# Mask added in the row maximum, FFN weights prepared by ScalarE, and half of one batch's output norm on VectorE

### What does this kernel compute?

```python
q, k, v = x @ wq, x @ wk, x @ wv                  # q, k: rope on the first 64 of 128 columns
s = (q @ k.T) * D ** -1 - 1e30 * mask             # mask: key after query
x = layernorm(x + (softmax(s) @ v) @ wo)
bw = mean(abs(w), axis=1, keepdims=True) * sign(w)         # of w1 and w2
h = gelu(x @ bw1.T + b1, approximate=False)
out = layernorm(x + h @ bw2.T + b2)
```

### Which lines change?

- The mask matmul goes. The row maximum, a reduction before, becomes one operation of VectorE that adds a row of mask values (zeros, with the causal triangle in its last 128 columns) to the scores, multiplies by -1, writes the result over the scores and takes its minimum; the exponential then has a scale of -1.
- Signs, mean magnitudes and the copies of the transposed signs of the FFN's weights are made by ScalarE.
- The copy of the projections by ScalarE takes only the columns that aren't turned, half of them; the sum of the turned ones no longer waits for it, and for the first batch VectorE does that sum.
- Tiles 2, 3, 6 and 7 of the seventh batch's output norm go from ScalarE to VectorE.
- Three more warming matmuls on zeros stand behind the first projections, and the orders of all engines are new (only pieces of them are shown).

```diff
...
-        ident_bf = sb("ident_bf", [P, P], BF16)
-        mask_bf = sb("mask_bf", [P, P], BF16)
+        mask_row = sb("mask_row", [P, T], BF16)
...
             def store(c):
                 sp.wait_ge(s_y, c + 1)
+                if c == LAST - 1:
+                    sp.wait_ge(s_y_half, 1)
                 sp.dma_start(out[c].rearrange("(n p) d -> p n d", p=P), res2[c % 2][:, :, :]).then_inc(s_stored[c % 2], 16)
...
-            pool.affine_select(out=mask_bf[:, :], in_=mask_bf[:, :], compare_op=ALU.is_ge, fill=MASKED,
+
+            diagonal = mask_row[:, T - P:T]
+            pool.affine_select(out=diagonal, in_=diagonal, compare_op=ALU.is_ge, fill=MASKED,
                                base=0, pattern=[[-1, P]], channel_multiplier=1).then_inc(s_const, 1)
 
...
             def rotation_sum(h, c):
-                pool.wait_ge(s_tok[h], c + 1)
+                pool.wait_ge(s_rot_mul[h], c + 1)
+                if c > 0:
+                    pool.wait_ge(s_qkT[2 * h + 1], c)
                 four = tok[:, TG * h:TG * (h + 1), :].rearrange("p n (j d) -> p n j d", d=D)
                 pool.tensor_tensor(four[:, :, :, 0:ROT], rot_cos[:, h, :, :, :], rot_sin[:, h, :, :, :],
...
-                    diagonal = hi == last
                     for n, (qp, kp) in enumerate(parts):
                         ins = pe.matmul(dst[:, lo:hi], qp[:, 0, me], kp[:, 1, lo - first:hi - first],
-                                        start=n == 0, stop=n == 2 and not diagonal)
-                    if diagonal:
-                        ins = pe.matmul(dst[:, hi - P:hi], ident_bf[:, :], mask_bf[:, :], start=False, stop=True)
+                                        start=n == 0, stop=n == 2)
                 ins.then_inc(s_score[r], 1)
 
...
             def turn_qk(n, c):
 
                 pe.wait_ge(s_rot_add[n // 2], c + 1)
+                pe.wait_ge(s_tok[n // 2], c + 1)
...
                 act.activation(prob[r % 3][:, 0:(r + 1) * P], pair_of["score", r, c][:, slice(*columns(r))], ACT.Exp,
-                               bias=negmax[:, r:r + 1], accum_out=rowsum[:, r:r + 1]).then_inc(s_exp[r], 1)
+                               scale=-1.0, bias=negmax[:, r:r + 1], accum_out=rowsum[:, r:r + 1]).then_inc(s_exp[r], 1)
+
+            def setup_signs():
+                act.wait_ge(s_ffn_in, 16 * 4)
+                act.activation(sgn1, w1_sb, ACT.Sign).then_inc(s_signs, 1)
+                act.activation(sgn2, w2_sb, ACT.Sign).then_inc(s_signs, 1)
+
+            def setup_magnitudes():
+
+                act.wait_ge(s_ffn_in, 16 * 4)
+                for f in range(NF):
+                    act.activation(magnitude[:, 0, f * D:(f + 1) * D], w1_sb[:, f, :], ACT.Abs, scale=1.0 / D,
+                                   accum_out=alpha1[:, f:f + 1])
+                act.activation(magnitude[:, 1, :], w2_sb, ACT.Abs, scale=1.0 / H, accum_out=alpha2[:, 0:1]).then_inc(s_sums, 1)
+
+            def setup_weights():
+                act.wait_ge(s_signs_pe, 1)
+                act.activation(sgn1T[:, :, :].rearrange("p f m -> p (f m)"), bank_of["sgn", 0, 0][:, :], ACT.Copy)
+                act.wait_ge(s_signs_pe, 2)
+                act.wait_ge(s_sums, 2)
+                act.activation(sgn2T[:, :, :].rearrange("p f m -> p (f m)"), bank_of["sgn", 1, 0][:, :], ACT.Copy
+                               ).then_inc(s_weights, 1)
...
-                act.activation(tok[:, TG * h:TG * (h + 1), :].rearrange("p n c -> p (n c)"), pair_of["qk", h, c][:, :],
+                act.activation(tok[:, TG * h:TG * (h + 1), :].rearrange("p n (j d) -> p n j d", d=D)[:, :, :, ROT:D],
+                               pair_of["qk", h, c][:, :].rearrange("p (n j d) -> p n j d", j=2, d=D)[:, :, :, ROT:D],
                                ACT.Copy).then_inc(s_tok[h], 1)
...
-                elif t == NT - 1:
+                elif t == (5 if c == LAST - 1 else NT - 1) and c < LAST:
                     ins.then_inc(s_y, 1)
...
             tok_copy(1, 0)
+            setup_signs()
             qkT_high(0, 0)
             qkT_high(1, 0)
             xT_high(0, 1)
+            xT_high(1, 1)
             qkT_high(2, 0)
-            xT_high(1, 1)
             exponentials(0, 0)
             exponentials(1, 0)
             exponentials(2, 0)
             qkT_high(3, 0)
+            setup_magnitudes()
+            tok_copy(0, 1)
             exponentials(3, 0)
-            tok_copy(0, 1)
-            tok_copy(1, 1)
...
             y_half(0, B - 1)
             second_norm(0, B - 2)
             second_norm(1, B - 2)
-            second_norm(2, B - 2)
-            second_norm(3, B - 2)
-            y_half(1, B - 1)
             second_norm(4, B - 2)
             second_norm(5, B - 2)
-            second_norm(6, B - 2)
-            second_norm(7, B - 2)
+            y_half(1, B - 1)
             second_norm(0, B - 1)
             second_norm(1, B - 1)
             second_norm(4, B - 1)
@@ -1402,33 +1422,14 @@
                 dve.wait_ge(s_prep_pe, 2)
                 dve.tensor_copy(wvo[:, :], bank_of["wvo", 0, 0][:, P:P + D]).then_inc(s_prep, 1)
...
-            def setup_signs():
-                dve.wait_ge(s_ffn_in, 16 * 4)
-                dve.tensor_scalar(neg1, w1_sb, 0.0, None, ALU.is_lt).then_inc(s_sums, 1)
-                dve.tensor_scalar(neg2, w2_sb, 0.0, None, ALU.is_lt).then_inc(s_sums, 1)
-                dve.wait_ge(s_sums, 3)
-                dve.scalar_tensor_tensor(sgn1, w1_sb, 0.0, neg1, ALU.is_gt, ALU.subtract).then_inc(s_prep, 1)
-                dve.scalar_tensor_tensor(sgn2, w2_sb, 0.0, neg2, ALU.is_gt, ALU.subtract).then_inc(s_prep, 1)
-
-            def setup_magnitudes():
-                dve.tensor_reduce(sum1[:, :], w1_sb, axis=AX.X, op=ALU.add,
-                                  apply_absolute_value=True).then_inc(s_sums, 1)
-                dve.tensor_reduce(sum2[:, :], w2_sb, axis=AX.X, op=ALU.add,
-                                  apply_absolute_value=True).then_inc(s_sums, 1)
-
-            def setup_weights():
-                dve.wait_ge(s_prep_pe, 3)
-                dve.tensor_copy(sgn1T[:, :, :].rearrange("p f m -> p (f m)"), bank_of["sgn", 0, 0][:, :])
-                dve.wait_ge(s_sums, 5)
-                dve.tensor_scalar(alpha1[:, :], sum1[:, :], 1.0 / D, None, ALU.mult)
-                dve.tensor_scalar(alpha2[:, :], sum2[:, :], 1.0 / H, None, ALU.mult)
-                dve.wait_ge(s_prep_pe, 4)
-                dve.tensor_copy(sgn2T[:, :, :].rearrange("p f m -> p (f m)"), bank_of["sgn", 1, 0][:, :]).then_inc(s_weights, 1)
-
             def row_max(r, c):
                 dve.wait_ge(s_score[r], c + 1)
-                dve.tensor_reduce(negmax[:, r:r + 1], pair_of["score", r, c][:, slice(*columns(r))], axis=AX.X, op=ALU.max,
-                                  negate=True).then_inc(s_max[r], 1)
+                if r == 0 and c == 0:
+                    dve.wait_ge(s_const, 5)
+                mine = pair_of["score", r, c][:, slice(*columns(r))]
+
+                dve.tensor_tensor_reduce(mine, mine, mask_row[:, T - (r + 1) * P:T], -1.0, -MASKED, ALU.add, ALU.min,
+                                         negmax[:, r:r + 1]).then_inc(s_max[r], 1)
...
             def second_norm(t, c):
-                if t % TG == 2:
+                if c < LAST and t == 2:
+                    dve.wait_ge(s_ln2, LN2_STEPS * (c + 1))
+                if c == LAST and t % TG == 2:
                     dve.wait_ge(s_ln2, LN2_STEPS * c + 5 * (1 + t // TG))
                 ins = dve.tensor_scalar(res2[c % 2][:, t, :], res2[c % 2][:, t, :], ln2[:, 7, t:t + 1], ln2[:, 6, t:t + 1],
                                         ALU.mult, ALU.add)
-                if t % TG == 3:
+                if c == LAST and t % TG == 3:
                     ins.then_inc(s_y_dve, 1)
+                if c < LAST and t == NT - 1:
+                    ins.then_inc(s_y_half, 1)
 
             def x1T_low(h, c):
...
+            def first_rotation_sum(h):
+                dve.wait_ge(s_rot_mul[h], 1)
+                four = tok[:, TG * h:TG * (h + 1), :].rearrange("p n (j d) -> p n j d", d=D)
+                dve.tensor_tensor(four[:, :, :, 0:ROT], rot_cos[:, h, :, :, :], rot_sin[:, h, :, :, :],
+                                  ALU.add).then_inc(s_rot_add[h], 1)
...
             rotate(0, 0)
             rotate(1, 0)
+            first_rotation_sum(0)
+            first_rotation_sum(1)
             x_squares(0, 1)
+            x_squares(1, 1)
             qkT_low(0, 0)
...
             hidden_low_half(1, 3, B - 1)
+            second_norm(2, B - 2)
+            second_norm(3, B - 2)
+            second_norm(6, B - 2)
             residual2(0, B - 1)
+            second_norm(7, B - 2)
             statistics2(0, B - 1)
+            second_means(0, B - 1)
             residual2(1, B - 1)
-            second_means(0, B - 1)
             statistics2(1, B - 1)
             second_means(1, B - 1)
             second_norm(2, B - 1)
...
```

(222 more changed lines are left out.)

743 lines of the change are left out of this document (330 added, 413 removed).

### What does the profiler show before the change?

The page is one execution under the profiler, slowest core; times in us unless marked ns, Lnnn a source line. Parts: engine busy times, 40 slices in busy tenths (PEclk is TensorE's granted clock), DMA queues, the critical chain, the costliest instruction groups (busy, mean ns, idle before and its releaser), DMA issues.

```text
span 289.1 us, 5187 instructions
## 1 busy us (share of the span) xinstructions
PE 267.8 (93%) x1531; PEld 211.5 (73%) x1531; DVE 231.7 (80%) x582; ACT 228.7 (79%) x390; POOL 166.3 (58%) x254
## 2 busy tenths in 40 slices
PE   8698799999999999999999999999999998999660
PEld 4577598897677868786888678867876777897430
DVE  2579979999987998789869896799799359254983
ACT  3366547637689778897899999689999989998992
POOL 3333215413343397376793988758829987899123
PEclk9969899999999999999999999999999999999995
DMA  7852462438639934573777237913693320202205
GB/s 183 144 75 59 127 78 48 87 78 189 177 76 238 171 56 94 133 175 75 119 172 177 69 77 200 224 24 82 174 224 88 84 72 1 73 2 73 73 3 145
DMA packets 58011, 31.94 MB, mean 110 GB/s; under 512 B 33408, under 2 KB 54400, under 8 KB 57984
## 3 DMA queue, kind: packets, MB, share of 16 engines
q1 hardware_dynamic: 57024, 30.76, 47.3%
q10 hardware_dynamic: 960, 0.85, 1.2%
HBM read 9.18 MB, written 4.19 MB: 46 GB/s over the span
## 4 chain that ended last, share of the span: by engine, by line
PE 83%; ACT 6%; DVE 5%; issue 4%; POOL 1%; ACTq 0%; POOLq 0%; DVEq 0%
PE pair L565 17%; PE bank L584 17%; PE bank L610 5%; PE bank L651 5%; PE bank L659 5%; PE bank L660 5%; PE bank L598 4%; PE pair L628 4%; PE pair L629 4%; ACT res L1051 3%; PE pair L668 2%; PE pair L641 2%; PE bank L617 2%; PE pair L643 2%; PE pair L642 2%
## 5 line engine op out<-in xcount | busy, mean ns | idle before, releaser
L378 POOL TENSOR_TENSOR hid_lo<-hid,hid_hi 128x1024 fp32r<-128x1024 f32 x28 | 66.4, 2389 | 27.8 <-ACT hid_hi L1024 27.8
L976 ACT ACTIVATE prob<-pair,negmax 128x128 f32<-128x128 f32 (+3 forms) x64 | 47.3, 742 | 18.8 <-DVE negmax L1430 15.1
L1430 DVE TENSOR_REDUCE negmax<-pair 128x1 f32<-128x128 f32 (+3 forms) x64 | 46.9, 748 | 12.0 <-PE pair L568 11.9
L584 PE MATMUL bank<-probT,xa 128*128 128x512 f32 (+3 forms) x160 | 54.7, 485 | 0.0
L584 PEld LDWEIGHTS bank<-probT,xa 128*128 128x128 f32 x160 | 28.9, 191 | 20.0 <-issue 15.6
L565 PE MATMUL pair<-qkT_hi 128*128 128x512 f32 (+3 forms) x96 | 39.5, 411 | 0.8 <-ACT tok L991 0.5
L1440 DVE STREAM_TRANSPOSE turned<-prob 128x128 f32<-128x128 f32 (+7 forms) x56 | 39.5, 725 | 0.6 <-ACT prob L976 0.6
L343 POOL TENSOR_TENSOR tok<-rot_cos,rot_sin 128x512 f32<-128x512 f32 x16 | 20.7, 1293 | 28.5 <-ACT tok L991 28.5
L565 PE MATMUL pair<-qkT_lo,qkT_hi 128*128 128x512 f32 (+3 forms) x96 | 33.3, 347 | 0.0
L565 PE MATMUL pair<-qkT_hi,qkT_lo 128*128 128x512 f32 (+3 forms) x96 | 33.3, 347 | 0.0
L1017 ACT ACTIVATE hid<-pair,b_sb,alpha 128x1024 f32<-128x1024 f32 x28 | 32.9, 1208 | 0.1
(11 more groups left out here) (117 smaller groups left out, 657.1 us busy)
## 6 DMA issues: line engine op xcount, KB each, us to landing
probT<-turned SPq DMA_DIRECT2D x96, 116.0 KB, 2.3
probT<-turned SPq DMA_DIRECT2D x128, 52.0 KB, 1.9
xq<-in_L_attn_x_dram SPq DMA_DIRECT2D x28, 128.0 KB, 3.7
xa<-in_L_attn_x_dram SPq DMA_DIRECT2D x7, 512.0 KB, 4.6
out_dram<-res SPq DMA_DIRECT2D x7, 512.0 KB, 3.2
hid<-in_L_ffn_w_dram SPq DMA_DIRECT2D x2, 256.0 KB, 3.2
out_dram<-res SPq DMA_DIRECT2D x2, 256.0 KB, 2.3
xa<-in_L_attn_x_dram SPq DMA_DIRECT2D x1, 256.0 KB, 3.6
```

Of the source, the lines that this page charges most:

```text
L378: pool.tensor_tensor(hid_lo[:, j, :], hid[:, j, :], hid_hi[:, j, :].bitcast(F32), ALU.subtract).then_inc(s_hid_lo[j], 1)
L584: ins = pe.matmul(bank_of["px", g, c][:, 0:n * P], xa[c % 2][:, j, :], probT[g][:, :, TG * j:TG * j + n, :].rearrange("p n m i -> p m n i" ...
L976: act.activation(prob[r % 3][:, 0:(r + 1) * P], pair_of["score", r, c][:, slice(*columns(r))], ACT.Exp, bias=negmax[:, r:r + 1], accum_out ...
L1430: dve.tensor_reduce(negmax[:, r:r + 1], pair_of["score", r, c][:, slice(*columns(r))], axis=AX.X, op=ALU.max, negate=True).then_inc(s_max[ ...
```

### How long did it take before?

| | before |
|---|---|
| time, median of 3 runs (lowest to highest) | 291.37 us (289.44 to 291.97) |
| time of the profiled execution | 290.87 us |
| its span | 289.1 us |
| PE (TensorE matmuls) busy | 267.8 us, 93% |
| DVE (VectorE) busy | 231.7 us, 80% |
| ACT (ScalarE) busy | 228.7 us, 79% |
| POOL (GpSimd) busy | 166.3 us, 58% |
| shares of the chain that ended last | PE 83%, ACT 6%, DVE 5%, issue 4%, POOL 1% |
| row maxima (DVE) | 64 operations, 46.9 us, mean 748 ns |

### What was predicted before the run?

PE was taken as the bound, busy for 185.62 of 186 us from 42 to 228 us. Mask matmuls, start, end and loss on DVE summed as 291.4 - 3.9 - 2 - 1 + 2 = 286.5 us, range 281.5 to 292.0.

### What happened to the run time?

Run time went down by 3.5%.

The kernel after takes 281.02 us (median of 4 runs, 280.63 to 282.19). The ratio to the kernel before is 0.9649, with a 95% interval of 0.9582 to 0.9716: 10.4 us, or 3.5%, faster. The profiled execution took 280.98 us, its span is 278.9 us, against 289.1 before.

A forecast was written before the change was run, and what follows sets the result against it.

The forecast's parts named there:

- The kernel is bound by PE (TensorE), full from 42 to 228 us.: Full stretch, 42 to 228 us: PE is busy for 185.62 of 186 us and sets the time.
- A mask matmul advances PE by 0.07 us, 3.9 us in all.: PE's full stretch: removing 56 of the 64 mask matmuls, 0.07 us each in the chain, saves 3.9 us.
- The first batch's eight: Mask matmuls of the first batch: they stand where PE waits for DVE, so removing them counts for little.
- The start: 2 us from the sign operations in DVE's chain.: DVE at 28 to 31 us: sign operations of 1.43 and 1.66 us go to ScalarE; PE's next work comes 2 us earlier.
- The end: 1 us from four norms on VectorE.: Seventh batch's norms, on ACT from 279.61 us: four moved to DVE let the last means end 1 us earlier.
- 2 us given back to VectorE's longer maxima and the new orders.: DVE, 42 to 100 us: 64 maxima longer by 0.1 us (6.4 us of DVE), plus new orders, lose 2 us.
- The strongest way to a slower kernel, a maximum at half pace,: DVE, 42 to 228 us: half-pace maxima add over 30 us, DVE becomes the bound, time ends at 305 us.

### Why was the prediction wrong?

It forecast 286.5 us, in a range of 281.5 to 292.0; measured were 281.02. The direction was right, and the gain is 10.4 us where 4.9 were forecast.

The main cause of the measured outcome: the new orders of all engines together with the lighter operations; neither gives the time without the other. With every operation of the new kernel but the old orders (and without the three added warming matmuls and the moved norms) it took 291.3 us, ratio to before 0.999 (0.9949 to 1.0032). With the new order of the start added it took 287.7 us, with the new orders throughout 282.2, and with half of the seventh batch's norm moved to VectorE 281.0. The orders in turn need the lighter operations: in the new kernel a bf16 matmul put back behind each row's scores cost 6.2 us, and the FFN weights' preparation put back on VectorE 5.1 us. The traces show the same by stretches, measured by when a share of TensorE's fp32 columns has started. From 12% to 80% of them it takes 176.0 us before, 175.3 with the new operations in the old orders, 176.1 in the new kernel with the matmuls put back, and 171.4 in the new kernel. Parts and orders don't add up; the three prices from the new kernel (6.2 + 5.1 + 1.2 us) make 12.5 and not 10.4. Not tested are the new orders with all of the old operations, and the added warming matmuls by themselves.

Step by step:

- **The kernel is bound by PE (TensorE), full from 42 to 228 us.** Right as far as it went: PE is busy for 185.67 of 186 us after the change too. But a full PE by the busy time didn't mean that shed work comes back as time. With only the mask matmuls gone and the old orders kept, the kernel took 288.8 us, about 2 us less by the ratio (0.5 to 3.4): PE idled for 2.6 us in this stretch and passed 1,011 matmuls, against 1,006 of the same kinds before and 1,041 after.
- **A mask matmul advances PE by 0.07 us, 3.9 us in all.** The term was too small. Put back into the new kernel, 64 such matmuls cost 6.2 us, 0.097 each. The chain's 0.07 us is the slot up to the next start; the matmul behind had a longer slot as well, 0.31 us against 0.24. The first batch's eight were counted for little, as standing where PE waits for DVE. But between 16 and 20 us the chain before ran through PE, and four of them were in it, the first three with 0.13 us each.
- **The start: 2 us from the sign operations in DVE's chain.** Too small, and incomplete in its reason. The start gave 5.5 us by 12% of TensorE's columns. Moving the preparation alone, with the old orders, gave nothing: 294.1 us (ratio 1.0139, 1.0043 to 1.0236), and with the mask moved too 291.3, 2.5 us more than with the mask alone. ACT then waited for the FFN's inputs and put five magnitudes ahead of the fourth exponential. With the new orders the preparation on ScalarE is worth 5.1 us. The traces show there the next batch's projection on TensorE ahead of the scores that wait; that this one move makes the difference was not tested by itself. Part of the 5.1 us is the clock: with DVE's signs in the way PE was granted 0.72 of full speed between 30 and 42 us, against 1.00 without.
- **The end: 1 us from four norms on VectorE.** Right. Undoing it cost 1.2 us by the medians, with intervals that overlap, and in the trace the last means started 1.1 us later, at the same pace of PE before them: from the last matmul's start to the end it was 9.0 us against 7.8.
- **2 us given back to VectorE's longer maxima and the new orders.** This is the step that failed most. The maximum itself was sized well: 691 ns on 512 columns against 677 for the reduction, and 139 ns for reading the result where 100 were estimated, 8.9 us in all. But DVE's total hardly rose, 231.7 to 232.3 us, because the preparation left it; DVE at 57.24 of 58 us between 42 and 100 us did not hold PE up. The orders were priced as a loss, and without them there was no gain: 291.3 us in the old orders, 281.0 in the new.
- **The strongest way to a slower kernel, a maximum at half pace,** didn't come; the pace per column is that of the reduction. The Trainium skill, VectorE: DVE Perf Modes, section "Two Vector instructions with no wait between them", says that an operation which also writes out its accumulator is two instructions, and the trace agrees: 64 reads stand behind the 64 maxima.

The range began at 281.5, half a microsecond above the measured time. The sum had a term for the new orders as a loss and none for what they could gain.

### What carries over to other kernels?

Where five engines run fixed orders side by side, an operation taken off a full engine can be worth little until the orders are set anew (here about 2 us for the mask matmuls in the old orders, 6.2 in the new ones); price a change with its orders, and put an allowance for them on the fast side as well as on the slow one. A short matmul costs the slot behind it too: compare the starts two matmuls on, with it and without, and not the one gap of the chain. Moving work off the engine that the chain names need not help when the engine that takes it stands in the next link (294.1 us here, against 291.4).

### What was not expected of the hardware?

- A 128-column bf16 matmul between fp32r matmuls of 512 columns cost 0.097 us at full clock, though the next matmul's start stood only 0.04 us behind its own.
- SyncE's order of DMA issues, changed alone, cost 26.6 us (291.3 to 317.9). A carry, the move of one group's transposed probabilities, is 16 issues of 0.59 us each, 10.3 us of SyncE in all, while the last transfer landed in 1.98 us. The first carry stood behind a blocked load and began at 36.46 us, where it had begun at 24.94.
- A wait of PE also cost in the stretch behind it: the same 21 transposes took 3.92 us before, behind a wait of 1.48 us and at a granted clock of 0.62, and 2.38 us after, with PE busy ahead of them and a clock of 1.00.
- The granted clock at the start differed between two kernels with the same order there and the same warming matmuls: between 15 and 20 us it was 0.50 in one and 0.66 in the other. Four runs of one kernel, the one with only the start's order new, took 284.49 to 288.46 us at mean clocks of 0.990 to 0.973.
